# The causal mask of a ViT block's scores: from a TensorE product to a ScalarE write into PSUM

**Profile.** One profiled execution on the slowest core, in us unless ns is written; L12 is line 12 of the kernel. 1 busy time (PEld: TensorE's weight loads), 2 busy tenths in 40 slices (PEclk: granted clock), 3 DMA queues, 4 the chain that ended last, 5 costly groups with the idle time before them and its releaser, 6 DMA issues.

```text
span 253.8 us, 5248 instructions
## 1 busy us (share of the span) xinstructions
PE 243.0 (96%) x2040; PEld 219.0 (86%) x2040; DVE 163.8 (65%) x385; ACT 148.1 (58%) x296; POOL 85.7 (34%) x92
## 2 busy tenths in 40 slices
PE   2989998999999999999999999999999999999995
PEld 1768876999999999888888989988998899889995
DVE  0359979999897648998738869959224522922421
ACT  2046986987588985668694545444547454745400
POOL 3278633966123416776501100005004990000000
PEclk9999999999999999999999999999999999999999
DMA  7995822124000031260510000002200450000011
GB/s 230 391 305 174 262 94 61 66 88 123 3 3 0 11 119 41 85 203 7 167 39 3 4 0 0 4 0 82 86 0 13 155 165 0 0 3 0 0 45 41
DMA packets 13208, 19.50 MB, mean 77 GB/s; under 512 B 1136, under 2 KB 8448, under 8 KB 13184
## 3 DMA queue, kind: packets, MB, share of 16 engines
q1 hardware_dynamic: 13184, 19.17, 23.3%
HBM read 18.12 MB, written 1.05 MB: 76 GB/s over the span
## 4 chain that ended last, share of the span: by engine, by line
PE 87%; DMA 3%; DVE 3%; SPq 2%; POOL 2%; ACT 1%; issue 1%; POOLq 0%; DVEq 0%; ACTq 0%
PE psum L353 84%; DMA raw<-w 3%; POOL w1l L695 2%; ACT w1h L607 1%; PE psum L392 1%; SPq L306 1%; PE psum L440 1%; PE psum L418 1%; PE psum L414 1%; PE psum L458 1%; DVE nk L764 0%; DVE w1l L872 0%; DVE x2t_l L833 0%; POOL rstd L666 0%; ACT ps L588 0%
## 5 line engine op out<-in xcount | busy, mean ns | idle before, releaser
L617 ACT ACTIVATE hid_h<-psum,keep_sb 128x512 fp32r<-128x512 f32 (+1 forms) x80 | 48.5, 606 | 64.2 <-PE psum L353 59.2
L877 DVE TENSOR_TENSOR hid_l<-hid,hid_h 128x512 fp32r<-128x512 f32 (+1 forms) x80 | 50.0, 637 | 51.1 <-ACT hid L618 50.9
L353 PE MATMUL psum<-w2h,hid_h 128*128 128x256 f32 x256 | 73.3, 286 | 0.0
L353 PE MATMUL psum<-w2h,hid_l 128*128 128x256 f32 x256 | 72.4, 283 | 0.0
L353 PE MATMUL psum<-w2l,hid_h 128*128 128x256 f32 x256 | 72.4, 283 | 0.0
L353 PE MATMUL psum<-x2t_h,w1h 128*128 128x512 f32 (+1 forms) x160 | 57.3, 358 | 1.2 <-DVE x2t_l L833 1.2
L353 PE MATMUL psum<-x2t_l,w1h 128*128 128x512 f32 (+1 forms) x160 | 56.0, 350 | 0.0
L353 PE MATMUL psum<-x2t_h,w1l 128*128 128x512 f32 (+1 forms) x160 | 55.5, 347 | 0.0
L353 PEld LDWEIGHTS psum<-w2h,hid_h 128*128 128x128 f32 x256 | 48.9, 191 | 2.4
L353 PEld LDWEIGHTS psum<-w2l,hid_h 128*128 128x128 f32 x256 | 48.9, 191 | 1.7
L353 PEld LDWEIGHTS psum<-w2h,hid_l 128*128 128x128 f32 x256 | 48.9, 191 | 0.0
(11 more groups left out here) (88 smaller groups left out, 288.1 us busy)
## 6 DMA issues: line engine op xcount, KB each, us to landing
raw<-w SPq DMA_DIRECT2D x48, 256.0 KB, 2.9
xt<-x_t SPq DMA_DIRECT2D x8, 384.0 KB, 5.2
out<-acc SPq DMA_DIRECT2D x8, 128.0 KB, 2.1
wtok_sb<-wtok_t SPq DMA_DIRECT2D x2, 384.0 KB, 4.2
b_sb<-b_rows SPq DMA_DIRECT2D x1, 512.0 KB, 3.9
keep_sb<-keep SPq DMA_DIRECT2D x1, 490.5 KB, 6.2
acc<-setup SPq DMA_DIRECT2D x1, 416.0 KB, 6.2
hid<-setup SPq DMA_DIRECT2D x1, 128.0 KB, 6.1
```

What stands on the lines that cost most here:

```text
L353: return pe.matmul(o, a, b, start=first, stop=last, skip_group_check=not group)
L617: act.activation(hid_h[:, fc, 0:width], ps, ACT.Relu, bias=b1)
L877: dve.tensor_tensor(hid_l[:, fc, 0:width], hid[:, k % HR, 0:width], hid_h[:, fc, 0:width].bitcast(F32), ALU.subtract).then_inc(hidl_ready, 1)
```

**Timings so far.**

| | before |
|---|---|
| time, median of 3 | 256.09 us (255.43 to 256.12) |
| profiled execution: its own time, its span | 255.61 us, 253.8 us |
| PE busy | 243.0 us (96% of the span) |
| PEld busy | 219.0 us (86%) |
| DVE busy | 163.8 us (65%) |
| ACT busy | 148.1 us (58%) |
| POOL busy | 85.7 us (34%) |
| the query copies (128x256 from PSUM), 16 of them | 473 ns in the mean |
| chain that ended last, PE's share | 87% |
| granted PE clock | 1.0 in the whole span |

**Computes.**

```python
h = tokens(x)                                   # patches @ W + b + pos_emb
xh = layernorm(h) split into heads              # b, 16 heads, t, 16
q = [rms_norm(xh W_DQ' W_UQ') , that W_QR']     # queries
k = [rms_norm(first half of xh W_DKV' W_UKV'), xh W_KR']
scores = einsum('bhqd,bhkd->bhqk', q, k) * scale
causal = triu(full((t, t), -inf), k=1)
attn = softmax(scores + causal)
h = h + (attn @ v) W_O'
h = h + ffn(layernorm(h))                       # 4 experts, 256 -> 1024 -> 256, mixed by a gate
```

**Patch.** The mask product on PE goes, with its bf16 identity and bf16 mask and the two GpSimd copies that made them. Instead ScalarE, behind a wait for its own second query copy (`q_taken`), writes the fp32 mask from SBUF into the PSUM columns that the queries have just left, and only then reports the queries as ready. The score products add to what stands there. The transposes of the queries set their start flag for the first one of a group alone.

```diff
             def scores(g):
-                if g == 0:
-                    pe.wait_ge(mask_ready, 1)
                 pe.wait_ge(qs_ready, g + 1)
                 pe.wait_ge(ks_ready, g + 1)
-                mm(main_bank(g)[:, 0:D], ident_b[:, :], causal_b[:, :].unsqueeze(1).to_broadcast([P, 2 * GI, T]), True, False, False)
                 sc = main_bank(g)[:, 0:D].rearrange("p (c h i k) -> p c h i k", c=NC_, h=4, i=2)
...
                 for c in range(NC_):
-                    r = pe.transpose(main_bank(g)[:, c * P:(c + 1) * P], normed[:, g % 4, c * P:(c + 1) * P], ident)
+                    r = pe.matmul(main_bank(g)[:, c * P:(c + 1) * P], normed[:, g % 4, c * P:(c + 1) * P], ident,
+                                  start=c == 0, stop=True, is_transpose=True, skip_group_check=True)
                 r.then_inc(qkt_done, 1)
...
                     r = act.activation(qs[:, g % 2, :, :, i, :], q, ACT.Copy, scale=kp("par")[:, i:i + 1])
-                r.then_inc(qs_ready, 1)
+                r.then_inc(q_taken, 1)
+
+                act.wait_ge(q_taken, g + 1)
+                act.activation(main_bank(g)[:, 0:D].rearrange("p (a k) -> p a k", k=T),
+                               kp("causal").unsqueeze(1).to_broadcast([P, 2 * GI, T]), ACT.Copy).then_inc(qs_ready, 1)
...
-            pool.tensor_copy(ident_b[:, :], kp("ident"))
-            pool.tensor_copy(causal_b[:, :], kp("causal")).then_inc(mask_ready, 1)
```

More of the change, by code:

```diff
@@ L8 @@
 F32R = mybir.dt.float32r
-BF16 = mybir.dt.bfloat16
 ALU = mybir.AluOpType
@@ L172, in build @@
         vs = sb("vs", [P, 2, NC_, 4, 2, 4, HD + 1])
-        ident_b = sb("ident_b", [P, P], BF16)
-        causal_b = sb("causal_b", [P, T], BF16)
         bnst = sb("bnst", [P, 4, 6])
@@ L233, in build @@
         st_out = sem("st_out")
-        setup_pe, setup_u, setup_done, zero_done, mask_ready = sem("setup_pe"), sem("setup_u"), sem("setup_done"), \
-            sem("zero_done"), sem("mask_ready")
+        setup_pe, setup_u, setup_done, zero_done = sem("setup_pe"), sem("setup_u"), sem("setup_done"), \
+            sem("zero_done")
         patch_done, hnt_done, proj_done, qkt_done = sem("patch_done"), sem("hnt_done"), sem("proj_done"), sem("qkt_done")
@@ L245, in build @@
         kn_ready = sem("kn_ready")
-        qs_ready, ks_ready = sem("qs_ready"), sem("ks_ready")
+        q_taken, qs_ready, ks_ready = sem("q_taken"), sem("qs_ready"), sem("ks_ready")
         s_ready, p_ready, pt_ready = sem("s_ready"), sem("p_ready"), sem("pt_ready")
```

**Estimate beforehand.** TensorE was taken to set the end through and behind the attention groups, with the chain leaving it only between 33 and 44 us. The terms +0.6 + 0.2 - 0.7 = +0.1 us gave 256.2 us, range 255.1 to 257.3.

**Effect.** Run time stayed within half a per cent, up by 0.26%.

| | before | after |
|---|---|---|
| time, median of 16 | 255.99 us (255.43 to 256.25) | 256.52 us (256.15 to 257.05) |
| ratio | 1 | 1.0026, interval 1.0018 to 1.0034 |

The changed kernel is slower by 0.5 to 0.9 us, 0.2 to 0.3% (the interval of the ratio times 256 us). The page of the changed kernel: ScalarE has 3.1 us more work and eight instructions more, and PE's share of the chain that ended last falls from 87% to 82%, ScalarE's rises from 1% to 7%.

A forecast was written before the change was run, and what follows sets the result against it.

The forecast's parts named there:

- +0.6 us early: Groups 0 and 1: the part of 1.1 us of ScalarE passes beyond 0.50 us idle time, delaying the return at 44 us.
- +0.2 us in groups 2 and 3: Groups 2 and 3, where ScalarE is also nearly full: 0.2 us added for hidden activations that come late.
- -0.7 us from the missing products: Groups 2 to 7, where TensorE sets the pace: about 0.12 us back per group, 0.7 us, at most 1.3 us.
- A missing product gives 0.12 us, not 0.21: Score products on TensorE: the wider 0.21 us step probably stays with the change of form, so a group returns about 0.12 us.
- A pass costs ScalarE 0.5 to 0.6 us: One 128x256 ScalarE pass per group that may not overlap: 0.5 to 0.6 us, against 0.47 us mean for a query copy.
- the return at 44 us: Where the chain returns to TensorE with the first group pair's transposed result, after 1.18 us waiting; forecast 0.6 us later.
- not by 1.1: Groups 0 and 1: the two passes were forecast to cost 1.1 us on a nearly full ScalarE.
- not 0.50: Before the second exponential: 0.50 us, the only ScalarE idle time forecast to lie where it helps.
- their 0.27 us: Groups 6 and 7, in the forecast for passes in groups 2, 3, 6 and 7 alone: they keep 0.27 us.
- The even price per pass: Experiments' rival: passes cost every group about the same, 0.67 us over eight groups wherever they lie; no chance given.

**Why the prediction held, and which term it missed.**

The prediction said 256.2 us, +0.1 us as the sum of +0.6 us early, +0.2 us in groups 2 and 3 and -0.7 us from the missing products, in a range of 255.1 to 257.3 us. Measured were 256.52 us, inside the range, and +0.5 to +0.9 us on the kernel before. That the sum came so near is in part luck: by the traces its early term was 0.3 us too large and a loss of 0.7 us in groups 4 and 5 was missing, and the two errors have opposite signs; and the range, 2.2 us wide, was several times the effect.

The main cause of the measured outcome: the mask passes lengthen ScalarE's queue, and PE, which had no idle time there, now stops for it. With the passes left out and nothing put in their place the kernel took 255.34 us, 0.7 to 1.4 us less than the kernel before, timed beside it; with them it was, in another round of timings, 0.5 to 0.9 us slower than the kernel before. So the passes cost about 1.7 us by the times (the midpoints, 1.0 + 0.67) and 1.3 us by the traces (0.85 us gained from the first query copy to the end without them, 0.49 us lost with them), and the missing products give back 0.85 to 1.0 us of it.

Term by term, in the traces, where a kernel's lag is the start of an instruction less the start of the same one in the kernel before:

- *A missing product gives 0.12 us, not 0.21, because the wide step belongs to the change of form and stays.* Right. In the changed kernel the first score product of groups 3, 4 and 5 started 0.20 to 0.21 us behind a plain product, as the context products do. With pass and product both left out, PE gained 0.23, 0.24 and 0.27 us in the three pairs of groups behind 44 us, 0.74 us in all, against the 0.7 us of the sum. Another 0.11 us came in groups 0 and 1, for which the sum had nothing.
- *A pass costs ScalarE 0.5 to 0.6 us.* Nearly: the instruction took 0.40 us, and the next one came 0.48 us later than without it. The Trainium skill, "ScalarE: Activation LUTs", section "What ACT_TABLE_LOAD costs", says that each pointer operand (a scale or bias read from a column of SBUF) adds about 93 ns to an activation. The trace agrees roughly with that: the mask pass without one took 398 ns in the mean, another copy without one, from PSUM to SBUF as the query copies are, 390 ns, and the query copies, which take their scale from such a column, 472 ns.
- *Groups 0 and 1: +0.6 us at the return at 44 us.* The place and the mechanism were right, the size was too large: in the trace the changed kernel loses 0.28 us between the first query copy and the first `up` product, and with the passes in groups 0 and 1 alone it loses 0.29 us. Less the 0.11 us that the changed kernel's profiled execution was late already at the first query copy, the two passes delayed ScalarE by 0.94 us at the key copies of group 1 (31.01 against 29.96 us), not by 1.1, and by 0.32 us at the exponential of group 1 (34.71 against 34.28): the slack between took 0.62 us, not 0.50.
- *Groups 2 and 3: 0.2 us lost.* Right, and by the cause that it named, hidden activations that come late: the 0.25 us that the two missing products give are used up in one stop at 57 us, where an `up` product starts 0.06 us after the end of the `hidden` step that frees its bank; the lag goes from 0.39 to 0.40 us.
- *"6 x 0.12 = 0.7 us for groups 2 to 7, which lie where TensorE sets the pace"*, with a loss counted in groups 2 and 3 alone. Here the step failed, for groups 4 and 5: TensorE did not set the pace there once the passes were in, and a loss of about 0.7 us, for which the prediction gave no reason to put it at nothing, was missing from the sum. The lag goes from 0.40 to 0.87 us there, +0.47 us, where -0.25 us was counted. With the passes in groups 4 and 5 alone it goes from 0.06 to 0.54 us, the same +0.48 us, and moves nowhere else. The slack was to be read in the trace of the kernel before: the exponential of group 4 ended at 89.36 + 0.42 = 89.78 us and PE's transposes of the probabilities started at 90.64, 0.86 us later; `hidden.3.0`, a `hidden` step of ScalarE, ended at 90.52 us, and `up.3.2`, which needs its bank, started at 91.00, 0.48 us later. Two passes stand in front of both with no idle time between and delay them by 0.88 us, and PE arrives 0.25 us earlier for want of the two products, so 1.1 us of relative delay met 0.86 and 0.48 us of slack. That leaves 0.6 to 0.7 us, and PE stopped twice, for 0.31 us each.
- Groups 6 and 7 kept their 0.27 us, as predicted.

The steps add up in the trace: +0.28 + 0.01 + 0.47 - 0.27 = +0.49 us from the first query copy to the end, against a timed +0.5 to +0.9 us. The even price per pass was the rival: with the mask by ScalarE in groups 2, 3, 6 and 7 the kernel took 256.05 us against 256.29 us before (-0.5 to +0.05 us), where an even price would have added 0.33 us. What stays open: the timed runs with two groups alone, +0.03 to +0.49 us for groups 0 and 1 and -0.1 to +0.6 us for 4 and 5, do not by themselves tell the local price from an even one; that rests on the traces, one execution of each kernel. The three partial kernels add up to the changed one in the traces (+0.31 + 0.49 - 0.23 = +0.57 us against +0.49), while the midpoints of their times add up to only about +0.26 us against +0.67; their intervals are too wide to call that a difference.

**What to carry to other kernels.**

Work that leaves the bottleneck engine (here PE) for one that is busy 58% of the time (here ScalarE) is not free: price it at the place, as the other engine's queue delay against the slack of the next thing that the bottleneck takes from that queue, and add up the delays over a stretch without idle time. The saving on the bottleneck counts against that slack too, since it arrives earlier. And read what an instruction gives back from the steps between starts with a neighbour of the same form, not from its recorded length (0.28 us recorded here, 0.12 us gained).

**What the runs showed of the hardware.**

- Behind a 128x256 product of the 128x128 form the first product of the 128x32 form started 0.20 to 0.22 us later, where a plain one followed at 0.12 us. The wide step did not depend on the type (bf16 or f32) of the product ahead. Behind 128x512 products, in groups 6 and 7 of the changed kernel, it was 0.32 us where plain ones followed at 0.22 to 0.23 us, so the change of form cost about 0.1 us in both places.
- An activation behind a semaphore that its own engine has just raised cost 0.48 us of queue for 0.40 us of run time (0.44 us where a table load stood behind it); the query copies, which overlap, follow each other at 0.36 us for 0.47 us each.
